# A graph layer with a ring of PSUM banks: the clearing moved to ScalarE, the gathers and node products re-slotted

### What is the reference?

```python
h = jnp.maximum(_layernorm(x, axis=-1), 0.0)
hW = jnp.einsum('nd,tdf->tnf', h, W_edge) + b_edge[:, None, :]
msg = hW[etypes, src]
seg = dst * T + etypes
counts = jax.ops.segment_sum(jnp.ones(E), seg, num_segments=N * T)
msg = msg / counts[seg][:, None]
agg = jax.ops.segment_sum(msg, dst, num_segments=N)
hN = jnp.einsum('nd,tdf->tnf', h, W_node) + b_node[:, None, :]
out = x + jax.nn.relu(hN[ntypes, jnp.arange(N)] + agg)
```

### Which lines change?

ScalarE clears a bank with a copy of zeros, one slot after its eviction instead of four, and TensorE waits for that at the first tile of the bank. The first four banks are still cleared by TensorE. The 25 matmuls of a TensorE gather are spread over six slots, with one slot of seven left free of them, in place of all seven. The node products of a block begin at slot 34 of the block in place of 32.

```diff
@@ -113,12 +113,12 @@
         assert first_tile_of_bank(k) > last_tile_of_bank(k - BANKS) + 3
 
     def zero_slot(k):
-        return evict_slot(k - BANKS) + 4
+        return evict_slot(k - BANKS) + 1
 
 
     NODES_LAST = max(evict_slot(NBK - BANKS) - STEP * LAST + 2, 8)
     DONE = last_tile_of_block(LAST - 1) + 1 - STEP * (LAST - 1)
-    assert 36 <= DONE and DONE + 8 <= NT - STEP * (LAST - 1) and 8 <= NODES_LAST <= NT - STEP * LAST - 4
+    assert 38 <= DONE and DONE + 8 <= NT - STEP * (LAST - 1) and 8 <= NODES_LAST <= NT - STEP * LAST - 4
 
     with ExitStack() as ctx:
         def sb(name, shape, dt):
@@ -291,6 +291,7 @@
         s_tile = sem("s_tile")
         s_copied = sem("s_copied")
         s_added = sem("s_added")
+        s_cleared = sem("s_cleared")
 
         s_srcb = [sem(f"s_srcb{k}") for k in range(2)]
         s_srch = sem("s_srch")
@@ -578,6 +579,12 @@
                     last = nc.scalar.activation(sums[:, :, 0:hi - lo - n], acc[:, k % BANKS, :, WIN_NODES + n:SPAN], ACT.Copy)
                 last.then_inc(s_copied, 1)
 
+            def clear_bank(k):
+
+                act.wait_ge(s_copied, k - BANKS + 1)
+                act.wait_ge(s_added, k - BANKS + 1)
+                nc.scalar.activation(acc_bank(k % BANKS), zeros[:], ACT.Copy).then_inc(s_cleared, 1)
+
             def rows_out(i):
                 act.wait_ge(s_gath, i + 1)
                 if i >= ROWS_PE:
@@ -609,6 +616,9 @@
                     for k in range(NBK):
                         if evict_slot(k) == s:
                             copy_bank(k)
+                    for k in range(BANKS, NBK):
+                        if zero_slot(k) == s:
+                            clear_bank(k)
                     g, r = divmod(s + PERIOD + 10, PERIOD)
                     if r == 0 and 2 <= g < G_GROUPS:
                         sources_to_half(g)
@@ -1004,9 +1014,6 @@
             unordered = pe.value_load(flag[0:1, 0:1])
 
             def clear_bank(k):
-                if k >= BANKS:
-                    pe.wait_ge(s_copied, k - BANKS + 1)
-                    pe.wait_ge(s_added, k - BANKS + 1)
                 nc.tensor.matmul(acc_bank(k % BANKS), lhsT=zeros[:, 0:P], rhs=zeros[:], start=True, stop=False,
                                  skip_group_check=True)
 
@@ -1115,9 +1122,9 @@
                         for t in range(NTY // 2 * (u - NODES_LAST), NTY // 2 * (u - NODES_LAST + 1)):
                             node(b, t)
                     return
-                if 32 <= u < 36:
-                    node(b, 2 * u - 64)
-                    node(b, 2 * u - 63)
+                if 34 <= u < 38:
+                    node(b, 2 * u - 68)
+                    node(b, 2 * u - 67)
                 if b == LAST - 1:
                     if u == DONE + 1:
                         counts(b)
@@ -1149,17 +1156,14 @@
                     if s % REG_GROUP == 0 and s + REG_GROUP < NT:
                         load_offsets(s + REG_GROUP)
                     for k in range(BANKS, NBK):
-                        if zero_slot(k) == s:
-                            clear_bank(k)
+                        if first_tile_of_bank(k) == s:
+                            pe.wait_ge(s_cleared, k - BANKS + 1)
                     tile(s)
 
+
                     i, r = divmod(s + PE_EVERY + 1, PE_EVERY)
-                    if s == 0:
-                        r = 0
-                        for j in range(0, 2 * NJ // 7):
-                            gather(1, j)
-                    elif 1 <= i < G_TILES and r < 7:
-                        for j in range(r * NJ // 7, (r + 1) * NJ // 7):
+                    if 1 <= i < G_TILES and r >= 1:
+                        for j in range((r - 1) * NJ // 6, r * NJ // 6):
                             gather(i, j)
                     b, u = divmod(s, STEP)
                     for back in range(3):
```

### What did one profiled run look like?

One profiled execution on the slowest core, in us unless ns is written; L12 is line 12 of the kernel. 1 busy time (PEld: TensorE's weight loads), 2 busy tenths in 40 slices (PEclk: granted clock), 3 DMA queues, 4 the chain that ended last, 5 costly groups with the idle time before them and its releaser, 6 DMA issues.

```text
span 917.5 us, 22733 instructions
## 1 busy us (share of the span) xinstructions
PE 837.2 (91%) x7458; PEld 630.9 (69%) x7458; DVE 680.9 (74%) x2760; ACT 162.6 (18%) x364; POOL 653.4 (71%) x698
## 2 busy tenths in 40 slices
PE   0599999999999999999999999999999999999986
PEld 0366767777777767677677677777677676777776
DVE  6877768778778778677687687787787776877656
ACT  3411111111111111111111111111111121121111
POOL 2577777777777777777777777777777677777770
PEclk9999999999999999999999999999999999999999
DMA  9433333333333333333333333333333333332230
GB/s 269 132 90 89 88 90 90 91 92 90 89 93 90 89 93 87 91 94 88 90 90 90 92 90 88 90 87 86 90 87 86 86 88 90 86 91 79 77 79 24
DMA packets 62131, 84.88 MB, mean 93 GB/s; under 512 B 13217, under 2 KB 50594, under 8 KB 61890
## 3 DMA queue, kind: packets, MB, share of 16 engines
q0 software_dynamic: 32352, 66.30, 27.8%
q1 hardware_dynamic: 15266, 9.99, 3.7%
q10 hardware_dynamic: 14400, 7.08, 2.9%
HBM read 79.32 MB, written 4.00 MB: 91 GB/s over the span
## 4 chain that ended last, share of the span: by engine, by line
PE 80%; DVE 10%; ACT 5%; issue 3%; DMA 1%; ACTq 0%; DVEq 0%; SPq 0%
PE p_gather L1050 45%; PE acc L1034 13%; PE p_even L1063 5%; PE p_even L1107 4%; ACT rows_pe L585 4%; PE p_odd L1107 4%; PE p_count L1041 3%; PE acc L1010 3%; DVE part L842 2%; DVE picks L762 2%; ACT sums L576 1%; DVE hT_m L786 1%; DMA x_sb<-in_x 1%; DVE onehot L753 1%; PE p_even L1085 1%
## 5 line engine op out<-in xcount | busy, mean ns | idle before, releaser
L457 POOL DMA_INDIRECT rows<-h_table,src_T x674 | 641.2, 951 | 222.9 <-issue 189.3
L1050 PE MATMUL p_gather<-h,picks 128*128 128x384 bf16 x2700 | 568.9, 329 | 19.4 <-ACT rows_pe L585 14.6
L762 DVE TENSOR_SCALAR picks<-src_h,pick_id 128x384 bf16<-128x384 f16 x900 | 350.2, 405 | 10.3 <-PE p_gather L1050 10.0
L1050 PEld LDWEIGHTS p_gather<-h,picks 128*128 128x128 bf16 x2700 | 237.6, 102 | 114.6 <-ACT rows_pe L585 21.2
L1034 PE MATMUL acc<-onehot,rows 128*128 128x112 bf16 x2022 | 230.0, 229 | 4.2 <-issue 2.6
L753 DVE TENSOR_SCALAR onehot<-iota_w,rel_T 128x112 bf16<-128x112 bf16 x782 | 204.1, 265 | 1.1 <-DVE rel_T L744 0.7
L1034 PEld LDWEIGHTS acc<-onehot,rows 128*128 128x128 bf16 x2022 | 141.7, 101 | 38.6 <-issue 13.2
L1041 PE MATMUL p_count<-onehot,one_col 128*128 128x112 bf16 x782 | 166.3, 213 | 0.2 <-ACT counts_T L592 0.2
L773 DVE TENSOR_TENSOR sums<-sums,acc 128x112 f32<-128x112 f32 x124 | 33.5, 270 | 165.2 <-ACT sums L576 150.1
L585 ACT ACTIVATE rows_pe<-p_gather 128x384 bf16<-128x384 f32 x108 | 52.9, 490 | 398.0 <-PE p_gather L1050 398.0
L576 ACT ACTIVATE sums<-acc 128x400 f32<-128x400 f32 (+3 forms) x125 | 62.3, 499 | 262.7 <-PE p_count L1041 262.7
(11 more groups left out here) (125 smaller groups left out, 324.4 us busy)
## 6 DMA issues: line engine op xcount, KB each, us to landing
rows<-h_table,src_T POOLq DMA_INDIRECT x674
src_b<-in_src ACTq DMA_DIRECT2D x36, 192.0 KB
nty_row<-in_node_type SPq DMA_DIRECT2D x1, 1562.5 KB
out<-outb SPq DMA_DIRECT2D x24, 64.0 KB, 1.8
h_table<-h SPq DMA_DIRECT2D x2, 672.0 KB
x_sb<-in_x SPq DMA_DIRECT2D x2, 448.0 KB, 6.9
h_table<-h SPq DMA_DIRECT2D x1, 576.0 KB
w_n<-in_L_gnn_W_node SPq DMA_DIRECT2D x1, 512.0 KB
```

Of the source, the lines that this page charges most:

```text
L457: return nc.gpsimd.indirect_dma_start(rows[:, slot].rearrange("p k d -> p (k d)"), None, table, bass.IndirectOffsetOnAxis(ap=idx, axis=0))
L762: nc.vector.tensor_scalar(picks[:, g % 2, j].rearrange("p (q e) -> p q e", q=PICK_GROUP), src_h[:, g % 2, :, 0:P], pick_id[:, j:j + 1], No ...
L1050: last = nc.tensor.matmul(p_rows, lhsT=picks[:, g % 2, j, q * P:(q + 1) * P], rhs=h3[:, j].rearrange("p k d -> p (k d)"), start=j == 0, st ...
```

### How fast was the old version?

| | before |
|---|---|
| median of 3 runs | 919.81 us (919.3 to 921.61) |
| the profiled execution, its time | 919.21 us |
| its span | 917.5 us |
| TensorE matmul busy | 837.2 us (91%) |
| VectorE busy | 680.9 us (74%) |
| GpSimd busy (its issuing pauses are not counted) | 653.4 us (71%) |
| ScalarE busy | 162.6 us (18%) |
| TensorE in the chain that ended last | 80% |
| granted clock of TensorE (1 is full speed) | 0.996 |

### What happened to the run time?

The edit saved 1.5% of the run time.

The changed kernel takes 905.73 us (904.60 to 906.73, four runs) against 919.55 beside it: ratio 0.9845, 95% interval 0.9825 to 0.9865, so 13.8 us faster. The profiled execution took 905.05 us with a span of 903.3 (before 919.21 and 917.5), at a mean granted clock of 0.984 (before 0.996).

A forecast was written before the change was run, and what follows sets the result against it. TensorE was taken as the bound, GpSimd just behind. Of some 40 us saved on TensorE, GpSimd's pace lets through 15 us at the last gather plus 5 us behind it: 20 us, 919.8 to 899.5 us, range 894 to 908.

The forecast's parts named there:

- TensorE sets the end before: Main loop before the change: TensorE bounds it, tiles running from 52.6 to 903.2 us, chain of waits 80% TensorE.
- GpSimd's pace takes over as the bound: Row of 674 gathers: GpSimd's pace limits the gain, so TensorE cannot cash all of some 40 us.
- The last gather would start at 880.3 us: End of GpSimd's row: 673 steps of 1.25 us put the last gather at 880.3 instead of 895.7, 15 us earlier.
- The slack that was read as 15 us: GpSimd's row of gathers before the change: only about 15 us of slack behind TensorE.
- With the ring drained: Last gather to TensorE's last tile: only the landing remains, 2.5 us instead of 7.5, so 5 us more.
- The 14.3 us behind the last tile stay: Tail from TensorE's last tile to the end of the span: unchanged at 14.3 us.
- Some 40 us less on TensorE: TensorE's loop: clears, waits for ScalarE's copies and node products' waits together free some 40 us.
- 27 for the clears: Bank clears on TensorE: 121 of 125 go, each holding back the next tile by 0.22 us, about 27 us.
- 8 for the copies: TensorE gathers waiting for ScalarE's previous copy: 11.3 us should mostly vanish, part may return at the reading tile; 8 counted.
- 7.8 for the node products: Node products waiting for VectorE's last scaling: 7.8 us between 100 and 800 goes with two slots more.
- The feared slow end: At each clear ScalarE waits for VectorE's addition, hands gathered rows over late; end near 930 us; chance of slower 0.02.

### Why was the prediction right in its direction and 6 us too low?

The forecast was 899.5 us in a range of 894 to 908; the kernel took 905.7. **The main cause of the result is that the change frees about 31 us of TensorE's time, and GpSimd's unbroken row of gathers lets only about 14 through.** With 49 of GpSimd's 674 gathers left out, the changed kernel took 887.98 us and the kernel before, with the same left out, 919.43: 31.4 us apart, against 13.8 in the full kernels.

- *TensorE sets the end before.* It held: relieving GpSimd of 49 gathers left the old kernel at 919.43 us, ratio 1.0004.
- *GpSimd's pace takes over as the bound.* It held: its longest pause between gathers fell from 2.4 to 0.3 us, and with less work for GpSimd the changed kernel fell from 905.73 to 887.98 us.
- *The last gather would start at 880.3 us, as every gather takes 0.95 us and a pause of 0.30.* **This step failed.** It started at 885.4. The typical 1.25 us was taken for the mean: 673 steps from 38.9 to 885.4 us are 1.258 us each, as the mean gather took 0.953 us (single ones up to 1.3) and the mean pause 0.305. The slack that was read as 15 us was 11.1, the fall in the sum of pauses (215.2 to 204.1 us). These 5.1 us are most of the miss; with the 0.9 and 0.2 us of the next two steps they make up its 6.2 us.
- *With the ring drained, only an estimated 2.5 us from the last gather to the last tile.* It was 3.4. The 2.5 us stood without a row; near the end the trace shows a landing of 2.60 us. The rest is TensorE's own work: from 882 us on it is busy with the last block's node products and the products of the block before it with the edge weights, and the chain that ended last leaves GpSimd at the gather of 879.0 us, five before the last.
- *The 14.3 us behind the last tile stay.* They were 14.5. About 1 us of this is TensorE's half clock, before and after: where the clock held, the same end took 13.4 us.
- *Some 40 us less on TensorE: 27 for the clears, 8 for the copies, 7.8 for the node products.* This was too high: 31.4 us showed once GpSimd was out of the way. Of the 11.3 us that gathers waited for ScalarE's copies between 100 and 800 us, 3.3 were to come back; 7.9 us came back, at the tile that reads the copy. From 100 to 850 us the waits for VectorE's one-hots grew from 0.7 to 3.4 us, and those of the products into `p_even` with the edge weights for its scalings from 1.2 to 4.0. The error cost nothing, since all beyond GpSimd's floor was lost anyway. How the 31.4 us divide was not measured: with only the clears moved to ScalarE the kernel gained 10.8 us, with only the gathers and node products re-slotted 11.7, but each stopped at GpSimd's floor.
- *The feared slow end*, ScalarE holding up the rows behind its clears: the wait for these rows is there (8.2 us from 100 to 850 us), but it does not set the end, and little of it is due to the clears: with the gathers and node products re-slotted and the clears left on TensorE it was already 6.5 us. The size given for this rival did not come out of its own terms either: a third of a microsecond in each of 782 slots would be some 260 us, while an end near 930 us needs about 50 us lost, if 40 are saved.

The half clock of TensorE (0.50 granted) from 855 to 878 us in the changed kernel is a sign of GpSimd's pace and not a cause: the chain that ended last holds only gathers there, and with extra matmuls that kept the clock at 1.00 until 880 us, the kernel was no faster (909.07 us). That run was expected within 1.5 us of 905.7. It came out 3.3 us slower, in part because the clock then fell at 885 us, where TensorE does not wait (about 1.4 us); its gathers also ended 1.7 us later, for which no cause was found. It also stayed open why four of the five executions with only the clears moved took some 5 us more than the fifth.

### What carries over to other kernels?

Before a saving on the bounding engine is summed, look for the engine right behind it, and read its floor from the mean step and not from the typical one; a row of transfers with a pause of 0.3 us ahead of each can be at its limit at 72% busy, and the longest pause tells it, not the share. Where two improvements each reach the same floor, measure them alone as well: here the clears alone gave 10.8 us, the new slots alone 11.7 and both 13.8, so either could have been left out for 2 to 3 us. The next gain lies with GpSimd: with 49 of its gathers left out the changed kernel fell from 905.73 to 887.98 us. One place to take them from is the last 32 tiles, whose rows all come by GpSimd; that was not tried.

### What did the hardware show that was not expected?

- A gather's end in the trace is not the landing of its rows. The chain of the changed kernel near its end (start, us):

```profile
877.78 0.94 POOL rows L458
879.03 2.60 DMA rows<-h_table,src_T
882.21 0.94 PE acc L1070 x8
```

  The second line is the gather after the first one, from its start to the landing of its rows: 2.60 us, though GpSimd is busy with one for 0.94. Earlier landings on the same chain took 3.65 us (from 676.6 us) and 5.16 us (from 361.0 us). The Trainium skill ("Perfetto Trace Analysis", the per-instruction lifecycle of a transfer that GpSimd issues) says that such an instruction ends in the profile when its descriptors are made and not when the data has moved; the trace agrees.
- Extra matmuls to hold TensorE's clock moved the half clock from a stretch where TensorE waits to one where it does not: eight node products took 2.03 us instead of 1.12. Products behind the last tile show the same two lengths (2.05 us in the changed kernel, at a granted clock of 0.50, and 1.13 at 1.00 with only the clears moved).
